# Queries' projection ahead of the first outputs in an attention step, and the first half's weights by expert summed by GpSimd

## What was changed

In an attention step TensorE makes the next queries' projection ahead of the first output products, and one half of the fourth tile's scores stands between the two pairs of output products. VectorE takes the first maximum of the fourth tile behind the first add, and the second add stands behind the queries' low half. In the expert stages GpSimd forms and sums the first half's weights by expert, in a product and three additions that halve, into the third of the four rooms that later hold the weights by feature; VectorE goes on to route the second half. The turn of the first half's weights stands two early units later on TensorE and ScalarE.

```diff
@@ tensor: step @@
                 score(n, 2, 0, hh, qq)
                 score(n, 2, 1, hh, qq)
-                if has_rest:
-                    pe.wait_ge(o_lo, n - 1)
-                    if b == 2:
-                        pe.wait_ge(wo_split, pair * 2 + (hh + 1))
-                    outputs(obank, 0, h2, ya_made)
                 if makes_values:
                     pe.wait_ge(v_lo, blocks_made(n))
...
                     project(Q, hq, bq, q_made)
                 if has_rest:
+                    pe.wait_ge(o_lo, n - 1)
+                    if b == 2:
+                        pe.wait_ge(wo_split, pair * 2 + (hh + 1))
+                    outputs(obank, 0, h2, ya_made)
+
+                score(n, 3, 0, hh, qq)
+                if has_rest:
                     pe.wait_ge(ya_added, n - 1)
                     outputs(obank, 2, h2, yb_made)
-
-                score(n, 3, 0, hh, qq)
                 score(n, 3, 1, hh, qq)
@@ vector: step @@
                 if has_rest:
                     add_first(n, b2)
-                    add_second(n, b2)
+
+                maximum(n, 3, 0)
                 if not (last and b == NB - 1):
                     queries_lo(hq, qn, n + 2)
-
-                maximum(n, 3, 0)
+                if has_rest:
+                    add_second(n, b2)
                 maximum(n, 3, 1)
@@ moe_stage @@
+        weighted_first = room[:, 2, :].rearrange("p (t k e) -> p t k e", k=TOPK, e=NE)
...
+            def first_weights():
+                part = tiles(0)
+                pool.wait_ge(coef_ready, 1)
+                pool.tensor_tensor(weighted_first.rearrange("p t k e -> p (t k) e"),
+                                   hot[:, part, :, :].rearrange("p t k e -> p (t k) e"),
+                                   coef[:, part, :].rearrange("p t k -> p (t k)").unsqueeze(2).broadcast_to(
+                                       [P, HALF * TOPK, NE]), ALU.mult).then_inc(sum_step, 1)
+                pool.wait_ge(sum_step, 1)
+                pool.tensor_tensor(weighted_first[:, :, 0:4, :], weighted_first[:, :, 0:4, :],
+                                   weighted_first[:, :, 4:8, :], ALU.add).then_inc(sum_step, 1)
+                pool.wait_ge(sum_step, 2)
+                pool.tensor_tensor(weighted_first[:, :, 0:2, :], weighted_first[:, :, 0:2, :],
+                                   weighted_first[:, :, 2:4, :], ALU.add).then_inc(sum_step, 1)
+                pool.wait_ge(sum_step, 3)
+                pool.tensor_tensor(comb[:, part, :], weighted_first[:, :, 0, :], weighted_first[:, :, 1, :],
+                                   ALU.add).then_inc(comb_ready[0], 1)
+
             for j in range(2, EJ + 1):
+                if j == EJ:
+                    first_weights()
                 pool.wait_ge(X.early_up, NB * (j - 1))
                 split_early(j)
@@ tensor and scalar: early units @@
-            for u in range(7, 12):
+            for u in range(7, 14):
                 early(u)
             turn_weights(0)
-            for u in range(12, EU):
+            for u in range(14, EU):
                 early(u)
@@ vector: route(h) @@
-                after(dve.tensor_tensor(coef[:, part, 0:PRIM], coef[:, part, 0:PRIM], gained[:, part, :], ALU.add))
-
+                ins = dve.tensor_tensor(coef[:, part, 0:PRIM], coef[:, part, 0:PRIM], gained[:, part, :], ALU.add)
+                if h == 0:
+                    ins.then_inc(coef_ready, 1)
+                    return
+                after(ins)
```

More of the change, by code:

```diff
@@ L950, in moe_stage @@
         hot_ready, hot_turned, hot_stored, rows_ready = sem("hot_ready"), sem("hot_turned"), sem("hot_stored"), sem("rows_ready")
-        comb_ready, comb_turned, comb_stored = sem("comb_ready"), sem("comb_turned"), sem("comb_stored")
+        comb_ready, comb_turned, comb_stored = [sem(f"comb_ready{h}") for h in range(2)], sem("comb_turned"), sem("comb_stored")
+        coef_ready, sum_step = sem("coef_ready"), sem("sum_step")
         sim_ready, similar_ready = sem("sim_ready"), sem("similar_ready")
@@ L1218, in turn_weights @@
             def turn_weights(h):
-                pe.wait_ge(comb_ready, h + 1)
+                pe.wait_ge(comb_ready[h], 1)
                 for i in range(HALF):
@@ L1301, in _ @@
             store_hot(1)
-            for u in range(5, 12):
+            for u in range(5, 14):
                 early(u)
             store_weights(0)
-            for u in range(12, EU):
+            for u in range(14, EU):
                 early(u)
@@ L1428, in route @@
                                         over(coef[:, part, :].rearrange("p t k -> p (t k)"), NE, 2), ALU.mult))
-                dve.tensor_reduce(comb[:, part, :], weighted.rearrange("p t k e -> p t e k"), AX.X, ALU.add).then_inc(comb_ready, 1)
-                dve.wait_ge(comb_ready, h + 1)
+                dve.tensor_reduce(comb[:, part, :], weighted.rearrange("p t k e -> p t e k"), AX.X, ALU.add).then_inc(comb_ready[1], 1)
+                dve.wait_ge(comb_ready[1], 1)
             route(0)
```

## The computation

```python
x = x + attention_a(layernorm(x))      # 16 heads of 128, full softmax over 2,048 keys, weights = codes * scales
x = x + moe(layernorm(x))
x = x + attention_b(layernorm(x))      # linear attention with random features
x = x + moe(layernorm(x))

# attention_a
scores = einsum('bqhd,bkhd->bhqk', q, k) / sqrt(128)
out = einsum('bhqk,bkhd->bqhd', softmax(scores), v) @ wo + bo

# moe: 32 experts, top 8; primary four, secondary four rerouted by similarity
router_probs = softmax(x @ gate_weight.T)
value, index = top_k(router_probs, 8)
weights = value / sum(value)
best_sim, best_i = max/argmax over primary of sim[secondary, primary]
new_secondary = where(best_sim < 0.5, secondary, primary[best_i])
combine = sum(one_hot(concat(primary, new_secondary), 32) * weights[..., None], axis=1)
for e in experts:
    g, u = split(x @ wgu[e].T)
    y = y + (silu(g) * u) @ wd[e].T * combine[:, e, None]
```

## The kernel as it stood

| | before |
|---|---|
| time, median of 3 runs (lowest to highest) | 2878.86 us (2869.67 to 2879.72) |
| profiled execution, its time | 2879.03 us |
| profiled execution, its span | 2877.2 us |
| TensorE (PE) busy | 2723.5 us, 95% |
| VectorE (DVE) busy | 2041.0 us, 71% |
| ScalarE (ACT) busy | 1623.8 us, 56% |
| GpSimd (POOL) busy | 1252.4 us, 44% |
| mean granted TensorE clock | 0.976 |
| GpSimd, one subtraction of 128x1024 f32, mean | 2.13 us |
| GpSimd, one subtraction of 128x512 f32 / 128x256 f32 | 1.37 us / 0.73 us |

### Profiler output for the unedited kernel

The page is one execution under the profiler, slowest core; times in us unless marked ns, Lnnn a source line. Parts: engine busy times, 40 slices in busy tenths (PEclk is TensorE's granted clock), DMA queues, the critical chain, the costliest instruction groups (busy, mean ns, idle before and its releaser), DMA issues. The chain is left out here.

```text
span 2877.2 us, 39331 instructions
## 1 busy us (share of the span) xinstructions
PE 2723.5 (95%) x14112; PEld 1718.4 (60%) x14112; DVE 2041.0 (71%) x2696; ACT 1623.8 (56%) x2193; POOL 1252.4 (44%) x918
## 2 busy tenths in 40 slices
PE   5999999999999999999999998999999785999999
PEld 2444444444444444444444444788888675798888
DVE  6777777777777777776776775986666566996665
ACT  5767767776777677776777775532222343432222
POOL 3433433433433434434434332376555242386554
PEclk9999999999999999999999999999999876999999
DMA  4999889989899898898998997152322111162332
GB/s 124 161 163 171 164 164 159 168 164 163 165 171 155 165 179 145 167 177 147 171 175 152 160 161 142 50 134 72 90 80 55 45 30 45 45 150 66 80 92 72
DMA packets 1099053, 369.74 MB, mean 129 GB/s; under 512 B 1069552, under 2 KB 1081200, under 8 KB 1092848
## 3 DMA queue, kind: packets, MB, share of 16 engines
q1 hardware_dynamic: 1098864, 367.34, 65.6%
HBM read 94.11 MB, written 4.72 MB: 34 GB/s over the span
## 5 line engine op out<-in xcount | busy, mean ns | idle before, releaser
L423 POOL TENSOR_TENSOR a_exponentials_lo<-a_exponentials,a_exponentials_hi 128x1024 f16<-128x1024 f32 x128 | 273.0, 2133 | 1038.7 <-ACT a_exponentials_hi L644 1038.7
L644 ACT ACTIVATE a_exponentials_hi<-a_exponentials 128x2048 f16<-128x2048 f32 x256 | 488.9, 1910 | 2.2
L634 ACT ACTIVATE a_exponentials<-a_scores_front,a_negmax 128x1024 f32<-128x1024 f32 x256 | 284.8, 1112 | 314.0 <-DVE a_negmax L727 314.0
L722 DVE TENSOR_REDUCE a_halfmax<-a_scores_front 128x1 f32<-128x1024 f32 x256 | 312.8, 1222 | 201.4 <-PE a_scores_front L471 201.3
L479 PE MATMUL a_out<-a_turned_hi,a_values_hi 128*128 128x512 f16 x1008 | 382.0, 379 | 0.0
L479 PE MATMUL a_out<-a_turned_hi,a_values_lo 128*128 128x512 f16 x1008 | 382.0, 379 | 0.0
L722 DVE TENSOR_REDUCE a_halfmax<-a_scores_back 128x1 f32<-128x1024 f32 x256 | 312.8, 1222 | 18.4 <-PE a_scores_back L471 5.9
L1059 POOL TENSOR_TENSOR mr_e_inner_lo<-mr_e_inner,mr_e_inner_hi 128x512 fp32r<-128x512 f32 x160 | 219.3, 1370 | 236.8 <-ACT mr_e_inner_hi L1289 236.8
L1119 PE MATMUL mr_banks<-normed_hi,mr_e_w_hi 128*128 128x512 f32 x768 | 303.8, 396 | 1.4 <-ACT mr_weights_by_expert L1278 1.4
L1119 PE MATMUL mr_banks<-normed_lo,mr_e_w_hi 128*128 128x512 f32 x768 | 302.2, 393 | 0.0
L1119 PE MATMUL mr_banks<-normed_hi,mr_e_w_lo 128*128 128x512 f32 x768 | 300.4, 391 | 0.0
(11 more groups left out here) (291 smaller groups left out, 5980.6 us busy)
## 6 DMA issues: line engine op xcount, KB each, us to landing
mr_weights_by_feature<-weights_by_expert SPq DMA_DIRECT2D x30, 768.0 KB, 6.9
mr_e_raw<-in_experts_w SPq DMA_DIRECT2D x48, 384.0 KB, 3.2
mr_weights_by_feature<-weights_by_expert SPq DMA_DIRECT2D x28, 512.0 KB, 7.3
mr_weights_by_feature<-weights_by_expert SPq DMA_DIRECT2D x38, 256.0 KB, 5.0
a_codes<-in_wqkv_codes SPq DMA_DIRECT2D x16, 385.5 KB, 4.2
a_scales<-in_wqkv_scales SPq DMA_DIRECT2D x16, 384.0 KB, 4.4
a_turned_hi<-a_exponentials_hi SPq DMA_TRANSPOSE x256, 4.7
a_turned_lo<-a_exponentials_lo SPq DMA_TRANSPOSE x256, 5.0
```

The costliest lines, as they stand in the source:

```text
L423: pool.tensor_tensor(El[t][:, 0:HALF], E[t][:, 0:HALF], Eh[t][:, 0:HALF], ALU.subtract)
L634: act.activation(E[t % 2][:, keys], half_of(t, half), ACT.Exp, bias=negmax[:, t:t + 1], scale=SCALE, accum_out=rowsum[qq][:, t, half:half ...
L644: act.activation(Eh[t % 2][:, :], E[t % 2][:, :], ACT.Copy).then_inc(e_hi, 1)
L722: dve.tensor_reduce(halfmax[:, t, half:half + 1], half_of(t, half), AX.X, ALU.max).then_inc(half_ready, 1)
```

## Timing with the edit

Change in run time: -0.93%.

| | before | after |
|---|---|---|
| time, median of 5 runs (lowest to highest) | 2878.86 us (2869.67 to 2879.92) | 2848.63 us (2842.21 to 2852.71) |
| span of the profiled execution | 2877.2 us | 2846.8 us |
| TensorE busy | 2723.5 us | 2716.3 us |
| VectorE busy | 2041.0 us | 2038.8 us |
| GpSimd busy | 1252.4 us | 1267.9 us |

The changed kernel takes 0.9907 of the time before (95% interval 0.9888 to 0.9926), 30 us less by the medians.

A forecast was written before the change was run, and what follows sets the result against it. The prediction took TensorE, busy for 95% of the span, to bound the kernel where the change acts. It summed 2878.9 - 17 (attention) - 10 (both expert stages) = 2852 us, with a range of 2839 to 2870 us.

The forecast's parts named there:

- 17 us of the 19.4 us: Attention: TensorE's wait for VectorE's first add, 0.33 us at 59 places, should go; 17 us counted as gain.
- the reserve of 2.4 us: Attention: the part of the 19.4 us wait for the first add not counted as gain, since only 17 us was kept.
- The tight place: Attention step: queries' low half, behind a 1.2 us maximum, would end near 1009.7, just where the keys' projection would start.
- the slower case that the prediction named: Attention: low half or bank-freeing add 0.6 us late in 64 steps, GpSimd's sums late: about 2887 us; slower chance 0.06.
- 3.45 us of waits: Each expert stage: TensorE's waits of 1.56 and 1.89 us for VectorE's sums by expert would go.
- 1.5 us of clock: Each expert stage, after the second wait: about 1.5 us gained from a TensorE clock that need not drop.
- the lead of VectorE: Expert stages: with 2.29 + 3.8 us off VectorE, second half's sums ready about 2.7 us before TensorE asks.
- GpSimd's cost: Expert stages: GpSimd needs some 8 us for the first half's sums (4.0 + 2.1 + 1.2 + 0.7).

## Afterwards

### Why the prediction was right in its sum, and where a step missed

**The main cause is one wait in attention.** In an attention step TensorE had to wait, at 59 places, until VectorE had added the first pair of output products and so freed their bank. The list of waits has 0.33 us for each, 19.4 us in all. The change puts one half of the next tile's scores between the two pairs and lets VectorE take the second add later. The wait is gone from the changed kernel's list of waits, a step takes 26.8 us instead of 27.1 us, and with this part alone the kernel took 2860.0 us against 2879.1 us, 19.1 us less of the whole 30 us. The prediction kept 17 us of the 19.4 us, and that it came so near is partly luck: two terms were too small and cancel. Counted from the start of one product to the start of another, the old wait cost 0.56 us a step (1.53 us against 0.97 us for the same stretch), some 33 us in all. What came back was also more than the reserve of 2.4 us: 5.3 us at the keys' projection, 1.4 us for the second add, and 2 us more in a wait that the profile puts down to issue. In 53 of 61 steps, the regular ones, a step went from 27.09 to 26.64 us; the others gave part of that back.

**The tight place was tight, and cost a little.** The prediction counted that the queries' low half would end just where the keys' projection wants to start. In the changed kernel the low half ends at 997.30 and the projection starts at 997.36, 0.30 us behind the last product of scores instead of 0.22 us. That is the 5.3 us over 58 steps. It grows when VectorE keeps its old order under TensorE's new one: the low half then stands behind the second add, TensorE waits for it at 58 places (16.6 us listed, 26 us from start to start), and the kernel took 2874.7 us, 0.9988 (0.9977 to 1.0) of before. This is a smaller form of the slower case that the prediction named. That case's price of about 2887 us does not add up as told: 0.6 us in 64 steps is 38.4 us, less the 19.4 us it puts 19 us on 2878.9 us, and with GpSimd's sums late as well, which takes the 10 us away, the time would be 2898 us.

**The projection ahead of the first outputs was not needed.** The prediction gave the projection and the scores between the outputs together as the change. With the first outputs left ahead of the projection, and only the half of the scores moved between the pairs, in VectorE's new order, the kernel took 2859.5 us, level with 2860.0 us.

**In the expert stages one term was left out.** The prediction said 3.45 us of waits and 1.5 us of clock in each stage, 10 us for both. The stages are shorter by 5.4 us (411.5 to 406.1 us) and 3.8 us (410.2 to 406.4 us), 9.2 us together, and with this part alone the kernel took 2870.9 us against 2879.1 us, 8.2 us less. The waits went as said. The clock stayed at its 2.4 GHz level behind the second turn, where waits of 1.89 and 0.72 us had been followed by 1.2 GHz for 6.8 us in the first stage and 3.4 us in the second. How long that level lasts is the difference between the two stages: with the old expert code five traces have 411.4 to 411.5 us in the three first stages where it lasted 6.8 us, and 410.2 us in the seven stages where it lasted 3.4 us. What was left out of the sum is a new wait in each stage: TensorE, now earlier, waits 0.99 and 1.19 us for GpSimd's low half ahead of the first outputs. Without it the clock's part is an estimated 2.3 us in the first stage (7.05 - 5.75 + 0.99) and 1.3 us in the second (6.10 - 5.96 + 1.19), so the prediction's 1.5 us for it was near.

**The step that failed is the lead of VectorE.** The prediction took 6.1 us off VectorE and said that the second sum would be ready about 2.7 us before TensorE asks. It was ready 0.45 us before. The early start of the second routing puts its chain of small operations at the same time as GpSimd's split of the fifth group's weights, and they took 5.8 us instead of 3.8 us; the sum itself took 3.95 us instead of 3.76 us. With the split held back until they were over, they took 3.8 us again. The trace of the kernel before had shown it: in the first routing, where GpSimd was splitting too, the same operations took 0.73 us each instead of 0.22 us. The Trainium skill says in "SBUF — State Buffer", section "Who interferes with whom", that a VectorE instruction with two inputs in SBUF contends with a GpSimd instruction that reads SBUF, and that a `tensor_reduce` never does on trn2. The trace agrees: the comparisons grew from 0.22 to 0.69 us, and the reduction of 4,096 elements took 4.42 us beside GpSimd's additions as well as with GpSimd idle. The transfers are no cause: the comparisons took 0.22 us with the DMA queues 0.86 busy, and 0.73 us with them at 0.00 while GpSimd was splitting.

The short lead held up neither turn. What follows the second turn hangs on it: VectorE, ScalarE and GpSimd work back to back from the sum's end (1850.71) to the end of the low half (1856.77) that TensorE waits for. A longer lead would not simply have removed that wait, though. In three of four stages with the new code VectorE waited 0.23 to 0.44 us there for the first half's spread weights, and TensorE's wait was longer by about as much (1.19 to 1.42 us instead of 0.99 us). Those weights were late because their write stood in SyncE's queue behind a load that waits for GpSimd's split: it started 0.40 us after the split, 1.7 us after ScalarE had made the copies. No run here puts the write ahead of that load.

**GpSimd's cost was near.** The prediction estimated 8 us for the sums on GpSimd; product and three additions took 3.65 + 2.41 + 1.30 + 0.74 = 8.1 us, against 2.29 + 3.8 = 6.1 us on VectorE, and were 1.6 us ahead of the turn. In "GPSIMD Engine Reference", section "8. Key points", the Trainium skill calls VectorE about twice as fast for elementwise work; in this form, with halving additions in place of a reduction, the trace has 1.3 times.

**Moving the turn alone does nothing.** With the first half's turn two units later and nothing else, the first wait went and the second grew to 3.57 us; the kernel took 2879.9 us against 2877.6 us. The stage gets shorter only with the 6 us taken off VectorE's chain. Those 6 us with the turn left in its old place were not run.

**1.2 us of the difference between the two traces are not shown to be an effect.** They lie in the linear attention stage, whose code is the same. It took 229.8 us in the trace of the kernel before and 228.5 us in the changed kernel, and 230.0 to 231.6 us in variants with either part of the change, with a part of it or with the later turn alone. Another 1.3 us of the first expert stage's 5.4 us (411.5 against 410.2 us) goes with the longer stretch at 1.2 GHz, which two of five traces with the old code did not have.

### What to carry to other kernels

When a bank is shared by two groups of products with another engine's add between them, put between the groups as much independent work as the add and its start take, and order that other engine so that its add does not stand behind something later; here TensorE's new order without VectorE's kept less than a quarter of the gain. Count what a wait of TensorE costs from start to start of its products, because the listed idle time left out 0.2 us of it in each step and all of a second wait. Ahead of moving a wait's place, ask whether its releaser ends sooner: if not, the wait appears again at the next place. When work goes to GpSimd, look at what VectorE does at the new time of every GpSimd operation, since short two-input operations took three times as long here, and at which DMA issues stand in order behind a wait for GpSimd.

### What was not expected of the hardware

- VectorE's operations on 128x32 f32 with two inputs in SBUF took 0.21 to 0.22 us with GpSimd idle and 0.59 to 0.76 us with GpSimd's 0.74 us operations beside them. A one-input `TENSOR_SCALAR` of 128x32 took 0.75 us instead of 0.18 us in the first routing as well. VectorE's product with one input in PSUM (4.87 us) and its large reduction (4.42 us) did not grow.
- It goes the other way too: with the split held back, GpSimd's first operation of 128x256 started at 1842.57 beside VectorE's product of 128x2048 with two inputs in SBUF (1842.53, 2.29 us) and took 2.84 us instead of 0.74 us.
- The second expert stage was the same to 0.1 us in all profiled executions with the same code (410.2 us in five kernels, 406.4 and 406.5 us in two), while the first one had two lengths with the old code, 410.2 us (two traces) and 411.4 to 411.5 us (three), by how long the clock stood at 1.2 GHz. Differences of a few us are therefore better read from that stage than from the whole time.
- One wait can be absent from the list of waits: the keys' projection started 0.06 us after the queries' low half ended both where the list names a wait (0.28 us) and where it names none.
